# Query store ahead of weight loads, key masks behind row scalings, and a ternary stage that adds its squares on VectorE

**Profile.** How to read it: one execution, slowest core, us unless ns; L and a number is a source line. 1 busy time by engine, 2 the same in 40 slices (tenths; PEclk the granted TensorE clock), 3 DMA queues, 4 the chain that set the end, 5 groups by cost and what they waited for, 6 DMA issues and landing times.

```text
span 1079.6 us, 17933 instructions
## 1 busy us (share of the span) xinstructions
PE 789.9 (73%) x6901; PEld 676.1 (63%) x6901; DVE 527.0 (49%) x1636; ACT 361.7 (34%) x842; POOL 279.1 (26%) x229
## 2 busy tenths in 40 slices
PE   4888941876398199999998656975685755988875
PEld 3677730766388178787886445753675744777665
DVE  5576442341033466666664877433332444766421
ACT  3444400323054065555462001111332532443430
POOL 5233116523503421212121000003025052322121
PEclk9999955787789599999998776555787957988985
DMA  7424323655676200000000000002547833210000
GB/s 185 117 68 129 108 68 120 184 169 151 200 240 184 74 1 2 1 1 1 1 1 1 1 0 1 1 7 90 162 145 213 241 82 99 68 50 1 2 20 19
DMA packets 70337, 86.65 MB, mean 80 GB/s; under 512 B 8124, under 2 KB 41805, under 8 KB 70253
## 3 DMA queue, kind: packets, MB, share of 16 engines
q1 hardware_dynamic: 67181, 79.22, 25.2%
q0 software_dynamic: 3072, 6.30, 2.0%
HBM read 64.59 MB, written 20.91 MB: 79 GB/s over the span
## 4 chain that ended last, share of the span: by engine, by line
PE 55%; DVE 19%; issue 8%; DMA 5%; POOL 4%; ACT 4%; another core or an unknown queue 2%; SPq 2%; POOLq 0%; DVEq 0%; ACTq 0%
PE banks L1218 7%; PE banks L1230 5%; PE banks L928 4%; PE banks L1302 3%; PE banks L1056 3%; DVE xn L1535 3%; PE banks L929 3%; PE banks L930 3%; PE banks L970 3%; PE banks L1311 3%; DVE x L2025 3%; PE banks L1322 3%; PE banks L1068 3%; PE banks L1079 2%; PE banks L1034 2%
## 5 line engine op out<-in xcount | busy, mean ns | idle before, releaser
L810 ACT ACTIVATE hT<-banks,wdown 128x128 f32<-128x128 f32 x304 | 85.8, 372 | 160.3 <-PE banks L1218 97.3
L1218 PE MATMUL banks<-xTs,wup 128*128 128x128 f32 x608 | 94.8, 308 | 23.9 <-ACT hT L810 17.9
L1218 PEld LDWEIGHTS banks<-xTs,wup 128*128 128x128 f32 x608 | 87.5, 222 | 28.2 <-issue 28.2
L540 POOL TENSOR_TENSOR kbd<-k,const 96x1248 fp32r<-96x1248 f32 x32 | 72.4, 2268 | 103.9 <-PE banks L1056 101.7
L749 ACT ACTIVATE pT<-banks 77x512 f32<-77x512 f32 x128 | 69.4, 591 | 81.8 <-PE banks L1056 81.8
L523 POOL TENSOR_TENSOR rstd<-vv,const 128x4 f32<-128x4 f32 x24 | 24.4, 1015 | 249.3 <-DVE vv L1526 249.3
L1230 PE MATMUL banks<-wdown,hT 128*128 128x128 f32 x608 | 86.3, 291 | 0.0
L1230 PEld LDWEIGHTS banks<-wdown,hT 128*128 128x128 f32 x608 | 81.0, 208 | 0.2 <-issue 0.2
L558 POOL TENSOR_TENSOR sh<-sh,rd 128x616 f32<-128x616 f32 x32 | 38.9, 1217 | 147.1 <-DVE rd L1570 147.1
L598 POOL DMA_INDIRECT xs<-xn,slot x48 | 46.6, 971 | 101.1 <-DVE slot L1808 87.7
L1877 DVE COPY ysb<-banks 128x128 f32<-128x128 f32 x76 | 22.0, 290 | 104.0 <-PE banks L1230 88.9
(11 more groups left out here) (315 smaller groups left out, 1829.5 us busy)
## 6 DMA issues: line engine op xcount, KB each, us to landing
wdown<-in_down SPq DMA_DIRECT2D x76, 258.0 KB
wup<-in_up SPq DMA_DIRECT2D x76, 256.0 KB
q<-queries SPq DMA_DIRECT2D x24, 256.0 KB
queries<-qc SPq DMA_DIRECT2D x8, 512.0 KB, 2.7
ys<-ysb SPq DMA_DIRECT2D x16, 256.0 KB
k<-keys SPq DMA_DIRECT2D x24, 156.0 KB, 4.4
xs<-zt SPq DMA_DIRECT2D x2, 1472.0 KB, 11.8
keys<-kc SPq DMA_DIRECT2D x8, 312.0 KB
```

Source lines behind the costliest of these rows:

```text
L540: pool.tensor_tensor(kbd[b % NB8][0:96, :, :, :].bitcast(F32R), kb, m, ALU.mult).then_inc(h8.kbd, 1)
L810: ins = act.activation(hT[T % 3][:, c, :], ps[:, T % 2, c * P:c * P + P], func, bias=wdown[T % NW][:, HID + c:HID + c + 1])
L1218: ins = pe.matmul(ps[:, T % 2, c * P:c * P + P], w_[:, c * P:c * P + P], xTs[T % 3][:, :], start=True, stop=True)
```

**Timings so far.**

| what | value |
|---|---|
| time, median of three | 1072.79 us |
| time of the profiled execution, its span | 1081.44 us, 1079.6 us |
| busy share of the span: PE, PEld, DVE, ACT, POOL | 73%, 63%, 49%, 34%, 26% |
| mean granted TensorE clock | 0.817 |
| stretch 880 to 912 us (last attention): PE busy, clock | 18.30 of 32 us, 0.71 |
| stretch 1018 to 1034 us (ternary stage): PE busy, clock | 9.75 of 16 us, 0.86 |
| stretch 1056 to 1079 us (its last group): PE busy, clock | 13.71 of 23 us, 0.50 |

**Computes.**

```python
def _L3_xattn_ref(x, y, Wq, bq, Wk, bk, Wv, bv, Wo, bo):      # 16 heads of 8; layer 0 has the same form
    q, k, v = _split_heads(x @ Wq + bq), _split_heads(y @ Wk + bk), _split_heads(y @ Wv + bv)
    weights = softmax(einsum('bhqd,bhkd->bhqk', q, k) / sqrt(D_HEAD), axis=-1)
    out = einsum('bhqk,bhkd->bhqd', weights, v)
    return out.transpose(0, 2, 1, 3).reshape(...) @ Wo + bo

def _L3_ffn_ref(x, W_fc, ln_w, ln_b, W_proj):
    h = einsum('btd,hd->bth', x, absmean(W_fc))               # absmean: to -1, 0, 1 by mean(|W|)
    h = gelu(h, approximate=False)
    h = layernorm(h, ln_w, ln_b)                              # over the 512 hidden columns
    return einsum('bth,dh->btd', h, absmean(W_proj))

x = x + tanh(g_xattn[0]) * _L0_xattn_ref(_layernorm(x), ctx_768, ...)
x = x + tanh(g_ffn[0]) * _L0_ffn_ref(_layernorm(x), ...)      # 8 experts, the best 2
...                                                           # layers 1 and 2
x = x + tanh(g_xattn[3]) * _L3_xattn_ref(_layernorm(x), ctx_768, ...)
x = x + tanh(g_ffn[3]) * _L3_ffn_ref(_layernorm(x), ...)
return x
```

**Modification.** It has three parts. (1) In layer 3, the ternary weights are loaded after the query store and roles of group 1; the steps of their rounding move from tiles 4, 5, 6, 7, 9 to tiles 6, 10, 11, 12, 14. (2) After each front's power inside a 16-head attention, GpSimd waits until VectorE has scaled the rows, and only then goes on to the next key mask. (3) In the ternary stage VectorE adds the four chunks of squares in two additions, so that TensorE takes one product for the row sums of a tile where it took four; the squares have two buffers; and the transposes of the next front are issued after the second tile of the output products instead of ahead of them.

```diff
@@ SyncE, layer 3
             query_roles(1, 0)
-            wait_done(sp, "ff", 2)
-            sp.dma_start(wfr[:, :], a["fc"]).then_inc(ld.l3, 16)
-            sp.dma_start(wpr[:, :, :], a["proj"]).then_inc(ld.l3, 16)
-            sp.dma_start(lnw[:, :, :], a["ln"]).then_inc(ld.l3, 16)
             for g in range(1, NG):
...
                 store_queries(1, g)
                 query_roles(1, g)
+                if g == 1:
+                    wait_done(sp, "ff", 2)
+                    sp.dma_start(wfr[:, :], a["fc"]).then_inc(ld.l3, 16)
+                    sp.dma_start(wpr[:, :, :], a["proj"]).then_inc(ld.l3, 16)
+                    sp.dma_start(lnw[:, :, :], a["ln"]).then_inc(ld.l3, 16)
@@ GpSimd, heads8
                     if b % GB == 2 and b // GB < NG - 1 + run:
-                        rsqrt_front(NG * phase + b // GB + 2)
+                        n = NG * phase + b // GB + 2
+                        rsqrt_front(n)
+                        if n not in DROPPED:
+                            pool.wait_ge(fr.xn, upto(n))
@@ ScalarE, ternary
                 def squares(g):
-                    if g:
-                        act.wait_ge(tn.y, g)
+                    if g >= 2:
+                        act.wait_ge(tn.sum, g)
                     for c in range(NC_HID):
                         act.wait_ge(tn.act, 4 * g + c + 1)
-                        act.activation(gq[:, c, :], gf[g % 2][:, c, :], ACT.Square).then_inc(tn.sq, 1)
+                        act.activation(gq[g % 2][:, c, :], gf[g % 2][:, c, :], ACT.Square).then_inc(tn.sq, 1)
                 gated(0)
-                for g in range(NG):
+                front(7 * NG + 1)
+                squares(0)
+                for g in range(1, NG):
+                    gated(g)
+                    squares(g)
                     if g < NG - 1:
                         front(g + 7 * NG + 1)
-                    squares(g)
-                    if g < NG - 1:
-                        gated(g + 1)
@@ TensorE, heads8
-                    if run and b == 5:
+                    if run and b == 9:
                         ternary_scale()
-                    if run and b == 9:
+                    if run and b == 13:
                         ternary_means()
...
                         hidden3(0)
+                        pe.wait_ge(tn.w, 5)
                         front(NG * phase + NG + 1)
@@ TensorE, ternary: outputs(g), and the loop that calls it
-                        for c in range(NC_HID):
-                            if t == 0:
-                                pe.wait_ge(tn.sq, 4 * g + c + 1)
-                            ins = pe.matmul(ps[:, bank, at + D + 1:at + D + 2], gq[:, c, t * P:t * P + P],
-                                            const[:, C_ONE:C_ONE + 1], start=(c == 0), stop=(c == NC_HID - 1))
+                        if t == 1 and g < NG - 2:
+                            front(g + 7 * NG + 2)
+                    pe.wait_ge(tn.sum, g + 2)
+                    for t in range(GB):
+                        bank, at = 4 + t // 2, t % 2 * 256 + D + 1
+                        ins = pe.matmul(ps[:, bank, at:at + 1], gs[:, 2, t * P:t * P + P], const[:, C_ONE:C_ONE + 1],
+                                        start=True, stop=True)
                     ins.then_inc(tn.y, 1)
...
-                    if g < NG - 2:
-                        front(g + 7 * NG + 2)
                     outputs(g)
@@ VectorE, heads8
-                    if run and b in (4, 5, 6, 7, 9):
-                        ternary_weights((4, 5, 6, 7, 9).index(b))
+                    if run and b in (6, 10, 11, 12, 14):
+                        ternary_weights((6, 10, 11, 12, 14).index(b))
@@ VectorE, ternary
                         front_b(g + 2, n)
+                    dve.wait_ge(tn.sq, 4 * g + 4)
+                    lk.link(dve.tensor_tensor(gs[:, 0:2, :], gq[g % 2][:, 0:2, :], gq[g % 2][:, 2:4, :], ALU.add))
+                    dve.tensor_tensor(gs[:, 2, :], gs[:, 0, :], gs[:, 1, :], ALU.add).then_inc(tn.sum, 1)
+                    if g < NG - 2:
                         front_c(n)
                     dve.wait_ge(tn.y, g + 1)
```

More of the change, by code:

```diff
@@ L224, in build @@
         gf = [place(f"gf{i}", [P, NC_HID, GT], F32, wregion) for i in range(2)]
-        gq = place("gq", [P, NC_HID, GT], F32, wregion)
+        gq = [place(f"gq{i}", [P, NC_HID, GT], F32, wregion) for i in range(2)]
+        gs = place("gs", [P, 3, GT], F32, wregion)
         assert wregion[0] <= wend
@@ L545, in heads8 @@
                         keys(run, b + 2)
-                    if run and b == 5:
+                    if run and b == 6:
                         pool.wait_ge(ld.l3, 48)
@@ L1128, in heads8 @@
                     if b % GB == 2 and g < NG - 1:
-                        if run and g:
-                            pe.wait_ge(tn.w, (0, 1, 5)[g])
+                        if run and g == 2:
+                            pe.wait_ge(tn.w, 1)
                         own_values(g + 1, 7)
@@ L1422, in ternary_scale @@
                 pe.wait_ge(tn.sum, 1)
-                pe.wait_ge(h8.qlo, NG + 2)
+                pe.wait_ge(h8.qlo, NG + 3)
                 pe.matmul(ps[:, 7, 0:2], const[:, C_ONE:C_ONE + P], ta[:, 8:10], start=True, stop=True)\
@@ L1429, in ternary_means @@
                 pe.wait_ge(tn.w, 3)
-                pe.wait_ge(h8.qlo, NG + 3)
+                pe.wait_ge(fr.lo, upto(7 * NG))
                 for c in range(NC_HID):
```

**Predicted.** The prediction named no single bound; it counted TensorE's waits, VectorE in the chain of waits, and TensorE's squares' products. Its terms, 12 (store) + 8 (masks) + 15 (ternary stage) = 35 us, gave 1038 us, range 1021 to 1054.

**After the run.** Change in run time: -4.6%.

The changed kernel takes 1020.73 us (median of four runs, 1018.53 to 1022.54) against 1069.94 us for the kernel before in the same comparison: a ratio of 0.954, with a 95% interval of 0.9494 to 0.9587. The profiled execution took 1020.75 us.

What follows compares the result with a forecast made beforehand.

Steps and rivals of the forecast that it cites:

- The query store: Last attention, group 1: storing queries at about 889 us removes nearly all of TensorE's 10.86 us wait; 11 to 14 us, 12 summed.
- The masks: Row scaling at four attention fronts: 3.2 us slower beside GpSimd's masks, counted as 2 us each, 8 us gained.
- The ternary stage: Final stage: three quarters of 13 us of squares' sums go, transposes' wait half covered, less VectorE additions; net 15 us.
- half-covered wait: Ternary stage: the 6.25 us wait ahead of a front's transposes is half covered by two tiles' output products.
- two additions on VectorE: Ternary stage, each group: a cost against the gain, estimated at 1.8 us, partly in the chain.
- The rounding at later tiles: Last attention: moving the ternary weights' rounding to later tiles costs and gains nothing by itself.
- The way to end slower: Both attentions: late masks stall TensorE 2.2 us at about 20 tiles, 44 us, giving about 1082 us; slower by over 1%: 0.02.

**Why the direction was right and the size was not.**

**The main cause.** The kernel is 49 us faster because TensorE waits less, has fewer products to do, and runs the products behind the shorter waits at a higher clock. In the traces, the three stretches that the change touches are 49.5 us shorter: 10.1 us in the first attention, 18.9 us in the last, 20.5 us in the ternary stage. TensorE is idle 20.4 us less in them and busy 29.1 us less. Of the 29.1 us, 12.4 us lie in the two attentions, where its instructions are the same in number (1528 and 1495), and the granted clock rose from 0.96 to 0.98 and from 0.83 to 0.93. The other 16.7 us lie in the ternary stage, where products of some 9.6 us are gone and the clock rose from 0.77 to 0.89. Undone one at a time in the changed kernel, the three parts cost 10.6 us (query store), 12.5 us (GpSimd's wait for the row scaling) and 23.1 us (ternary stage) by the medians, 46 us together; by the ratios to the kernel before, 54 us.

**The step that failed.** The forecast added up the waits at about their length or less, and gave the products at the low clock behind them about 1 us in the query store's term and no number elsewhere. By stretch its terms were 4, 16 and 15 us; the traces show 10.1, 18.9 and 20.5 us. About 19.5 us of the 49.5 us are the same products done faster (12.4 us in the attentions, an estimated 7 us in the ternary stage: the 16.7 us less the 9.6 us). Against that, the idle time fell by no more than the forecast's terms for waits had it: 20.4 us against some 22 us (11 for the store, 8 for the masks, 3 for the transposes).

**The query store: right.** The prediction took 10.9 us of wait plus a little low-clock work, 12 us. With the loads put back ahead of the store alone, TensorE waited 10.71 us again, the kernel took 10.6 us more by the medians and 14.4 us by the ratios, and the last attention 12.0 us more. TensorE was busy 99.97 us in that attention instead of 96.32 us.

**The masks: the mechanism was right, the term too small.** The prediction counted four fronts at 2 us, 8 us: it took 3.2 us of slower scaling to be partly hidden. Without GpSimd's wait the kernel took 12.5 us more by the medians, and by the stretches of its trace 18.0 us: 7.6 us in the first attention with two fronts and 10.4 us in the last with three. That trace is of the longest of its four executions, so a front cost between 2.5 us (medians) and 3.6 us (traces). In the first attention nothing but this wait was changed, and from the kernel before to the changed one it is 10.1 us shorter where the forecast had 4 us. The scaling (4.43 us beside two masks, 1.11 us without) holds up the next maximum on VectorE, TensorE waits 2.69 us for that, and the products behind the wait run slower: one group of products takes 1.94 us where it takes 1.08 us in the changed kernel. In the two attentions of that trace the waits for maxima are 12.3 us longer, and TensorE is busy 7.4 us longer with the same products.

The count of four was right for the kernel before, but the store and the masks are not separate gains, as the forecast had them. The front at tile 3 of the last attention took 1.11 us in the kernel before, since the masks had ended during the 10.9 us wait for the queries. With the store moved and no wait of GpSimd it takes 4.41 us. So the new wait also keeps a cost from arising that the earlier store would have brought.

This is the row for the scaling in the view of a single line, in the kernel without GpSimd's wait, over the first attention's two fronts (minimum, median and maximum in ns, first and last start in us; 128x128 each):

```profile
L1540 DVE TENSOR_SCALAR xn<-x,mv,rstd x8: 332/970/2401, 50.6 to 82.4; 128x128 f32<-128x128 f32 x8
```

and in the changed kernel, over the same stretch:

```profile
L1542 DVE TENSOR_SCALAR xn<-x,mv,rstd x8: 336/337/340, 51.0 to 75.2; 128x128 f32<-128x128 f32 x8
```

One scaling takes 0.34 us alone and up to 2.40 us beside a mask, while the mask keeps its 2.27 us. The Trainium skill says, in "SBUF — State Buffer", section "Who interferes with whom", that VectorE in a mode that uses both of its port pairs, which tensor_scalar can enter, shares one pair with GpSimd as a lock, and that whoever issues first holds it for its whole instruction while the other "fully blocks". These rows agree with the block; no run here shows which mode the scaling was in.

**What the wait of GpSimd moved, rather than removed.** In the last attention of the changed kernel the masks that were held back at the third front run beside two steps of the weights' rounding on VectorE. One step takes 2.49 us where it takes 0.48 us in the kernel before, and TensorE waits 2.17 us for VectorE's output step behind it. Timeline of the changed kernel:

```profile
934.78 4.94 POOL L542 TENSOR_TENSOR kbd<-k,const 96x1248 fp32r<-96x1248 f32 x2 [1.91 <-DVE xn L1542]
...
937.52 2.49 DVE L2116 TENSOR_SCALAR low<-wpr,ta 128x512 f32<-128x512 f32 x1
...
941.38 0.49 PE L1093 MATMUL banks<-a_raw,oT 128*128 128x128 f32 x2 [2.17 <-DVE oT L1622]
```

In all, TensorE's waits for that output step rose from 2.6 us to 6.8 us in the last attention. In the ternary stage both kernels keep the same hold: four scalings take 2.05 us instead of 1.11 us, a GpSimd addition of 1.26 us runs beside the first of them, and TensorE waits for them. No run tries to take these away.

**The ternary stage: mis-sized, 15 us forecast, 20.5 us by the traces, 23.1 us undone.** The prediction took 10 us for the products that go and about 3 us for a half-covered wait, and held back some microseconds for the two additions on VectorE, an estimate of 1.8 us for which it named no rows; the rest of its 15 us can only be the low clock of the last group, which it named without a number. From the traces: the squares' sums fall from 16 times 0.8 us to 4 times 0.8 us, 9.6 us; the waits ahead of the transposes from 2.90 and 6.25 us to 1.22 and 3.12 us, 4.8 us; the waits for x rise by 1.0 us. The additions take 1.2 and 0.7 us, and TensorE has no wait for them. The term that was missing is the last group. In the kernel before it took 13.9 us at a granted clock of 0.50, where the group ahead of it took 7.3 us at 1.00; in the changed kernel it took 6.3 us at 0.73, where the group ahead took 4.6 us at 1.00. So 6.6 us of low clock became 1.6 us, another 5 us. The first and the last rows of the last group in the kernel before:

```profile
1055.85 2.09 PE L1449 MATMUL banks<-wc,gf 128*128 128x129 f32 x8 [3.04 <-DVE x L2142]
...
1068.01 1.71 PE L1454 MATMUL banks<-const,gq 128*128 128x1 f32 x8
```

and the whole last group of the changed kernel:

```profile
1002.75 5.48 PE L1456 MATMUL banks<-wc,gf 128*128 128x129 f32 x32 [3.04 <-DVE x L2153]
1008.06 0.95 PE L1463 MATMUL banks<-const,gs 128*128 128x1 f32 x8
```

The wait ahead of the group is 3.04 us in both. Together with 1.3 us at the start of the second group this makes 19.7 us of the 20.5 us. With the whole stage put back into the changed kernel, two groups ran at 0.50 and the stage took 79.6 us, so what the low clock takes there varies; this part of the 23.1 us is shown by the traces, and not isolated by a run of its own. With only the squares' sums put back the kernel took 7.1 us more (9.3 us by the ratios), with only the transposes' place put back 3.6 us (9.6 us); what the whole stage costs beyond the two stays open.

**The rounding at later tiles: right, nothing shown.** With the steps back at the earlier tiles the kernel took 1018.16 us against 1020.73 us.

**The way to end slower did not come.** Late masks were to make TensorE wait about 2 us at most tiles. In the last attention of the changed kernel it waits for a mask 0.9 us in all.

**What to carry to other kernels.**

A wait of TensorE is to be priced with the products behind it: in the trace of this kernel without GpSimd's wait, 12.3 us more of waits came with 7.4 us more of busy time for the same products. When an engine's queue holds work that blocks another engine's short instruction on the critical path, letting the long one wait can win, even if it has to start 2 us later; but look at what it will then run beside, since here two held-back masks met the rounding steps instead. When one stall is taken away, look at what its idle time had been covering, such as masks that had run out before the scaling came. A profiled execution above its median should be cut at marks and compared stretch by stretch before its difference is read: here 11 us of 61 lay in a stretch that the change doesn't touch.

**What the runs showed of the hardware.**

- Without GpSimd's wait, a mask took 2.27 us beside VectorE's scaling, as it does alone, and one scaling 0.34 us to 2.40 us. VectorE's maximum, which reads the banks, took 0.79 us beside that mask and 0.79 us with no mask beside it.
- In the changed kernel, two masks beside the rounding steps took 4.94 us where two take 4.50 us, and one step 2.49 us where it takes 0.48 us: both engines were held there.
- In the kernel with the whole ternary stage as before, TensorE ran a group of 14.70 us at a granted clock of 0.50, the lower of its two levels (1.2 of 2.4 GHz), while it was busy in all 14.70 us. Ahead of it stood a wait of 6.25 us. The next group, of the same products, took 8.1 us at 0.89.
- Behind a wait of 2.69 us, in the first attention without GpSimd's wait, TensorE's granted clock was 0.67 over 5.1 us; it was 1.00 in the 8.4 us ahead of the wait.
- The stretch between the attentions, which is the same in all kernels here, took between 716 and 737 us in eight profiled executions.
